# Edge attributes times attention on GpSimd; window base taken off on VectorE, loads of message rows in two queues

## The edit

In `messages` the product `ea * scaled` moves from VectorE, where it was two instructions of 256 columns, to GpSimd, as one instruction of 512 columns ahead of the scatter in each step. In `flow_sums` the subtraction moves from ScalarE to VectorE, as one tensor_scalar with the two operations subtract and multiply by -1. VectorE's step changes from one-hots, sum to subtraction, sum, one-hots. ScalarE's loop keeps only the issue of its half of the loads, each for its own group, with the same wait as SyncE's half (for the product four groups back).

```diff
--- before.py
+++ after.py
@@ -1830,7 +1830,7 @@
     H, O, SHIFTS = 256, 128, 7
     names = ("scaled", "z_ready", "z_copied", "bn1", "stats1", "std1", "recip1", "rstd1", "normed1", "turned",
              "hidden", "u_ready", "g_ready", "half", "comb", "bn2", "stats2", "std2", "rstd2", "centered", "gained",
-             "message", "places", "turns", "loads", "hots", "pass", "shift", "edge_steps")
+             "message", "places", "halves", "turns", "loads", "hots", "pass", "shift", "edge_steps")
     S = {n: core.sem(f"x3_{n}") for n in names}
     in_ = [core.sem(f"x3_loaded{h}") for h in range(4)]
     mask_in = [core.sem(f"x3_masks_loaded{h}") for h in range(4)]
@@ -1987,6 +1987,8 @@
 
         @block.gpsimd
         def _(pool):
+            pool.sem_inc(S["scaled"], CREDIT)
+
             def scatter(k):
                 pool.wait_ge(S["places"], k.done)
                 pool.wait_ge(S["message"], k.done)
@@ -2000,11 +2002,18 @@
                 for j in range(TG):
                     nc.gpsimd.dma_start(a.spare[h, j], a.pos[:, j:j + 1]).then_inc(sent[h], 16)
 
+            def scale(k):
+                pool.wait_ge(in_[k.h4], k.landed(10))
+                nc.gpsimd.tensor_tensor(scaled[:, k.h4, :], ea[:, k.h4, :], scaled[:, k.h4, :],
+                                        ALU.mult).then_inc(S["scaled"], 1)
+
             def step(at):
+                if at(2):
+                    scale(at(2))
                 if at(-3):
                     scatter(at(-3))
 
-            count = passes(pool, step, behind=3)
+            count = passes(pool, step, ahead=2, behind=3)
             for h in range(2):
                 pool.wait_ge(sent[h], count * (64 * IT2) + 64)
 
@@ -2133,17 +2142,10 @@
 
         @block.vector
         def _(dve):
-            for n in ("scaled", "hots", "z_copied", "bn1", "stats1", "recip1", "rstd1", "comb", "bn2", "stats2", "rstd2",
+            for n in ("hots", "z_copied", "bn1", "stats1", "recip1", "rstd1", "comb", "bn2", "stats2", "rstd2",
                       "centered", "gained"):
                 dve.sem_inc(S[n], CREDIT)
             tt, stt = nc.vector.tensor_tensor, nc.vector.scalar_tensor_tensor
-
-            def scale(k, part):
-                e = slice(part * GE // 2, (part + 1) * GE // 2)
-                dve.wait_ge(in_[k.h4], k.landed(10))
-                last = tt(scaled[:, k.h4, e], ea[:, k.h4, e], scaled[:, k.h4, e], ALU.mult)
-                if part == 1:
-                    last.then_inc(S["scaled"], 1)
 
             def place_rows(k):
                 dve.wait_ge(in_[k.h4], k.landed(10))
@@ -2228,7 +2230,7 @@
                     if not at(2):
                         dve.sem_inc(S["edge_steps"], 1)
                 if at(2):
-                    scale(at(2), 0)
+                    dve.sem_inc(S["halves"], 1)
                 if p:
                     moments(p, st2, mv2, "stats2")
                 if k:
@@ -2247,7 +2249,6 @@
                     nc.vector.reciprocal(rs2[:, p.h2, :], sd2[:, p.h2, :]).then_inc(S["rstd2"], 1)
                     center_and_gain(p, [3])
                 if at(2):
-                    scale(at(2), 1)
                     place_rows(at(2))
                 if p:
                     scale_and_offset(p)
@@ -2337,27 +2338,14 @@
 
             @block.scalar
             def _(act):
-                act.sem_inc(S["rel"], CREDIT)
-
-                def load(k):
+                def step(at):
+                    k = at(0)
+
                     act.wait_ge(S["sums"], k.back4)
                     act.dma_start(row[64:P, k.h4, :, :].rearrange("p j c -> p (j c)"),
                                   rows[k.span(1), 64:P].rearrange("a p f -> (a p) f")).then_inc(in_[k.h4], 16)
 
-                def relative(k):
-                    act.wait_ge(in_[k.h4], k.landed(2))
-
-                    act.wait_ge(S["hot"], k.back4)
-                    nc.scalar.activation(rel[:, k.h4, :], row[:, k.h4, :, H], ACT.Identity,
-                                         bias=a.baseB[:, k.span(1)], scale=-1.0).then_inc(S["rel"], 1)
-
-                def step(at):
-                    if at(0):
-                        relative(at(0))
-                    if at(3):
-                        load(at(3))
-
-                passes(act, step, ahead=3)
+                passes(act, step)
 
             @block.vector
             def _(dve):
@@ -2368,8 +2356,15 @@
                 nc.vector.tensor_copy(win[:], a.win0[:]).then_inc(s_win, 1)
                 dve.wait_ge(s_win, 3)
                 dve.wait_ge(s_init, 2)
-                for n in ("hot", "added"):
+                for n in ("rel", "hot", "added"):
                     dve.sem_inc(S[n], CREDIT)
+
+                def relative(k):
+                    dve.wait_ge(in_[k.h4], k.landed(2))
+
+                    dve.wait_ge(S["hot"], k.back4)
+                    nc.vector.tensor_scalar(rel[:, k.h4, :], row[:, k.h4, :, H], a.baseB[:, k.span(1)], -1.0,
+                                            ALU.subtract, ALU.mult).then_inc(S["rel"], 1)
 
                 def one_hots(k):
                     dve.wait_ge(S["rel"], k.done)
@@ -2390,9 +2385,11 @@
                     if at(-1):
                         begin = dve.value_load(win[0:1, at(-1).span(1)], min_val=0, max_val=NP - AWIN)
                     if at(2):
-                        one_hots(at(2))
+                        relative(at(2))
                     if at(-1):
                         add_sums(at(-1), begin)
+                    if at(2):
+                        one_hots(at(2))
 
                 count = dve.value_load(a.passes[0:1, 0:1], min_val=1, max_val=NBIN)
                 with dve.Fori(0, count) as p:
```

## The computation

```python
concat = jnp.concatenate([xn[col], xn[row]], axis=-1)
logits = jax.nn.leaky_relu(concat @ w_att + b_att, SLOPE)
flow_in = jnp.concatenate([xn[col], edge_attr], axis=-1)

def direction(mask, w1, b1, g1, be1, w2, b2, g2, be2):
    attn = _masked_softmax(logits, mask[:, None])
    h = attn * flow_in
    h = _block(h, w1, b1, g1, be1)      # relu(layernorm(h @ w1 + b1) * g1 + be1)
    h = _block(h, w2, b2, g2, be2)
    h = jnp.where(mask[:, None], h, 0.0)
    return jax.ops.segment_sum(h, row, num_segments=n)
flow_d2t = direction(row < col, ...)
flow_t2d = direction(row > col, ...)
```

## The kernel as it stood

| what | before |
| --- | --- |
| time, median of 3 runs | 7320.57 us (7316.58 to 7324.79) |
| profiled execution | 7343.05 us, span 7341.3 us |
| VectorE, TensorE, ScalarE, GpSimd busy | 68%, 73%, 30%, 45% of the span |
| scatter of the messages (L1995), 816 on GpSimd | 837.1 us busy, 1059.8 us idle before them |
| L2351, subtraction of the base, 204 on ScalarE | first starts at 6388.5 us, last at 7264.2 us |
| load of message rows from each queue, 132.0 KB | 2.6 us (SyncE's) and 3.0 us (ScalarE's) from issue to landing |

### Profiler output for the unedited kernel

One profiled execution on the slowest core, in us unless ns is written; L12 is line 12 of the kernel. 1 busy time (PEld: TensorE's weight loads), 2 busy tenths in 40 slices (PEclk: granted clock), 3 DMA queues, 4 the chain that ended last, 5 costly groups with the idle time before them and its releaser, 6 DMA issues. The chain is left out here.

```text
span 7341.3 us, 151131 instructions
## 1 busy us (share of the span) xinstructions
PE 5346.7 (73%) x39221; PEld 4522.2 (62%) x39221; DVE 4976.8 (68%) x18021; ACT 2182.0 (30%) x5581; POOL 3299.3 (45%) x3304
## 2 busy tenths in 40 slices
PE   4998998355555667877774594999999999744443
PEld 2777777244444436666662354999999989644443
DVE  4888887555555437777775686999999999722223
ACT  1000000100000010000000593877787777500000
POOL 1777775277777407777760001444444444300000
PEclk7999999665556658999997557999999999855555
DMA  1333333122222202222231233444444444322221
GB/s 54 88 83 87 86 88 65 27 62 62 63 63 63 38 11 62 64 66 66 66 60 39 80 88 74 125 125 125 124 125 125 125 125 124 89 62 62 62 61 49
DMA packets 405001, 571.18 MB, mean 78 GB/s; under 512 B 110481, under 2 KB 246218, under 8 KB 404830
## 3 DMA queue, kind: packets, MB, share of 16 engines
q1 hardware_dynamic: 244766, 287.21, 14.8%
q0 software_dynamic: 143872, 255.90, 13.8%
q10 hardware_dynamic: 16320, 27.59, 1.1%
HBM read 497.49 MB, written 72.78 MB: 78 GB/s over the span
## 5 line engine op out<-in xcount | busy, mean ns | idle before, releaser
L557 POOL DMA_INDIRECT e_rows<-table_dram,e_idx x1632 | 1598.3, 979 | 567.9 <-issue 507.3
L1995 POOL DMA_INDIRECT message_rows_dram<-x_row,x_pidx x816 | 837.1, 1026 | 1059.8 <-ACT x_row L2082 859.4
L770 POOL DMA_INDIRECT e_rows<-table_dram,e_idx x816 | 819.1, 1004 | 248.5 <-issue 246.0
L2045 PE MATMUL bank<-x_w,x_hid 128*128 128x128 f32 x6528 | 832.1, 276 | 5.8 <-ACT x_hid L2090 5.8
L2045 PEld LDWEIGHTS bank<-x_w,x_hid 128*128 128x128 f32 x6528 | 811.6, 192 | 24.9 <-ACT x_hid L2090 6.3
L813 PE MATMUL bank<-e_rows,e_hot 128*128 128x160 f32 x1632 | 456.4, 453 | 488.9 <-DMA e_rows<-table_dram,e_idx 242.6
L627 PE MATMUL bank<-e_hot,e_prod_v 128*96 128x96 f32 x4896 | 798.1, 273 | 0.0
L622 PE MATMUL bank<-e_hot,e_prod_s 128*128 128x128 f32 x3264 | 729.4, 307 | 69.0 <-DVE l_acc_x L690 44.7
L2327 PE MATMUL bank<-a_hot,a_row 128*128 128x128 f32 x1632 | 417.2, 437 | 484.4 <-DVE a_acc L2386 461.2
L577 ACT ACTIVATE e_hid<-bank 128x256 f32<-128x256 f32 x408 | 156.4, 383 | 1960.9 <-PE bank L600 1951.4
L669 DVE TENSOR_TENSOR e_prod_s<-bank,e_rows 128x128 f32<-128x128 f32 x1632 | 460.0, 282 | 377.2 <-DMA e_rows<-table_dram,e_idx 376.4
(11 more groups left out here) (400 smaller groups left out, 10635.7 us busy)
## 6 DMA issues: line engine op xcount, KB each, us to landing
x_ea<-in_attr64T SPq DMA_DIRECT2D x408, 128.0 KB
x_scaled<-attn_rows_dram SPq DMA_DIRECT2D x408, 128.0 KB
e_rows<-table_dram,e_idx POOLq DMA_INDIRECT x2448, 2.6
a_row<-message_rows_dram ACTq DMA_DIRECT2D x204, 132.0 KB, 3.0
a_row<-message_rows_dram SPq DMA_DIRECT2D x204, 132.0 KB, 2.6
e_attr<-in_attr64T SPq DMA_DIRECT2D x408, 64.0 KB
g_wide<-low_rows_dram SPq DMA_DIRECT2D x204, 128.0 KB, 3.0
x_attn_wide<-attn_rows_dram SPq DMA_DIRECT2D x408, 64.0 KB
```

What stands on the lines that cost most here:

```text
L557: nc.gpsimd.indirect_dma_start(rows[:, k.h4, j, :], None, t.table, bass.IndirectOffsetOnAxis(ap=idx[:, k.h4, j:j + 1], axis=0)).then_inc(r ...
L770: nc.gpsimd.indirect_dma_start(rows[:, k.h4, j, :], None, t.table, bass.IndirectOffsetOnAxis(ap=idx[:, k.h4, j:j + 1], axis=0)).then_inc(r ...
L1995: nc.gpsimd.indirect_dma_start(a.rows, bass.IndirectOffsetOnAxis(ap=pidx[:, k.h2, j:j + 1], axis=0), row[:, k.h2, j, :], None).then_inc(se ...
L2045: nc.tensor.matmul(o[:, s * O:(s + 1) * O], hid[:, s, c, e], w2[:, s, c, :], start=(j % 2 == 0 and s == 0 and c == 0), stop=False, skip_gr ...
```

## Timing with the edit

Faster: a run takes 7.8% less time than it did.

The changed kernel takes 6752.55 us (median, 6743.04 to 6752.76) against 7321.91 us before in the same comparison: ratio 0.922, 95% interval 0.9204 to 0.9236. That is 569 us less; 460 were forecast, and the time lies inside the range, 13 us from its lower end.

The account below looks back on a forecast made before the run. The sums were taken as bound by a closed ring, then by TensorE's 2.08 us product and the loads' ring. 7320.6 us less 445 (sums) and 15 (messages) gave about 6860 us, range 6740 to 6960.

Parts of the forecast that it names:

- a ring in the sums by source: Sums by source: product, load issue, subtraction, one-hots and addition wait in turn, about 4.3 us a group; opening it gains near 445 us.
- both links: Sums by source: the subtraction then waits only for the landing, and the addition goes ahead of the one-hots; no separate sizes.
- 2.1 us a group in the sums: Sums by source after the change: expected time of a group, 204 x 2.1 = 430 us, with TensorE's product at 2.08 us.
- a ring of some 6 us over three groups: Sums by source: product, load issue 0.5 us, landing 3.0 us, subtraction, addition, and the product three groups later.
- what a rising clock would add: Sums by source: a TensorE clock above the half clock would add a little to the gain; no figure given.
- the sum: Sums by source: 204 groups at 2.1 us make 430 us instead of 876, a gain near 445 us.
- slower landings at the higher rate: Loads of the sums: longer landings at the doubled rate would take some of the gain away; no figure given.
- took 15 us: Messages: gain expected from moving VectorE's 2 x 0.40 us a group to GpSimd.
- the most that could be had at 30 us: Messages: upper limit of the gain, as TensorE waited for VectorE only 19.5 us in 1200 us.
- two to three times had been estimated: Messages: GpSimd's product against VectorE's 0.81 us; it was to fit in GpSimd's about 5 us idle a group.
- The strongest way to a slower kernel: Messages: GpSimd's product holds VectorE up by over 2.5 us a group, eating the 460 us, about 7340 us; slower: chance 0.02.

## Looking back

### Why the prediction was right, and where its sizes were off

The forecast of about 6860 us was 107 us too high. Some 70 us of that lie in the sums and 34 us in the messages, both to the same side, and the time is inside the range of 6740 to 6960 us by 13 us.

**The main cause: a ring in the sums by source was opened.** Before, in every group of that stage, ScalarE's queue put the subtraction of the base behind a load that waited for the last product; the one-hots waited for the subtraction; and VectorE made the one-hots ahead of the addition that frees the bank for TensorE. Product, load issue, subtraction, one-hots and addition stood end to end, 4.30 us a group. After the change a group takes 1.76 us, and the stage 358 us instead of 873: 515 of the 569 us. The forecast said this, and it held. With the messages' part of the change alone, the sums stayed at 872 us.

**Which half of it did the work: either one.** With VectorE's order alone changed (addition first), and the subtraction still on ScalarE behind the waiting load, the stage took 433 us. With subtraction and loads alone moved, and the one-hots still ahead of the addition, it took 411 us. So either half alone gives 439 or 462 of the 515 us, and they do not add up: a ring is opened by breaking one of its links. These gains include TensorE's clock, which rose in both runs (0.50 before, 0.78 to 0.83 with the order alone, 0.80 to 0.95 with the move alone). The forecast named both links, and did not say that one would bring most of the gain. The subtraction's own length matters little: it takes 0.23 us on VectorE and took 0.30 us on ScalarE.

**Where the forecast was short: 2.1 us a group in the sums.** It was worked out with TensorE's product (the eight matmuls of a group) at 2.08 us, the half clock of the profile before. That was taken as a limit by itself and as a term in a ring of some 6 us over three groups: product, issue and landing of a load, subtraction, addition, product. The step that failed is that a duration of the waiting kernel was carried over. With less waiting TensorE was granted 0.97 to 1.00 of full speed in the stage (0.50 before), which is 2.4 GHz instead of 1.2 GHz, and the product took 1.13 us. On the mean of 185 groups in the middle of the stage, the ring of the changed kernel is 5.3 us over three groups: 0.18 us from the end of a product to the issue of a load, 3.31 from the issue to the subtraction, 0.26 from there to the addition, 0.29 for the addition, 0.10 to the product and 1.17 for the product. With 2.08 us in the last place it would be 6.2 us, 2.07 us a group: the 2.1 of the forecast. The forecast called what a rising clock would add "a little"; it was most of the 70 us that the stage gave beyond the sum. It also allowed for slower landings at the higher rate, and these did not come. The Trainium skill, page "TensorE: Matmul & The Clock Gate", section "What's actually happening", has an idle array at 1.2 GHz and a busy one at 2.4 GHz; the trace agrees, with 0.50 granted while TensorE sat waiting about 2.2 to 2.6 us in each group of 4.3 us, and up to 1.00 with waits of about 0.4 to 1.0 us.

That this ring sets the 1.76 us was shown by letting the landing close a ring of four groups: VectorE worked one group ahead and not two, a group took 1.53 us, the waits for landings fell from 113 to 43 us, and the same loads went at 175 GB/s instead of 153. So neither the bytes nor VectorE's own work had set the time.

**The messages: right in kind, too small.** The forecast took 15 us and put the most that could be had at 30 us, because TensorE's matmul rows showed 19.5 us of waiting for VectorE in 1200 us, all of it ahead of the product that brings in the mask and the layernorm's gains (the gains' product). The stage gained 49 us, and the kernel with this part alone 0.64% (interval 0.47% to 0.81%). The term was mis-sized by its row: the weight loads of the same line had sat idle for 45.1 us, 11.5 us after the change, and these 34 us in 1200 us are 52 us over the stage. A short wait costs more than its matmul row shows, because the row counts idle time only from the end of the record before it: that record lasts 0.27 us, where the next matmul otherwise starts 0.11 us after its start. From start to start, the distance to the gains' product fell from 0.35 to 0.12 us on the mean (0.63 us in a group whose row shows a wait of 0.36), which is 0.23 us a group or 47 us over the stage. The windows say the same: in one and the same 400 us TensorE finished 2906 matmuls instead of 2824.

**GpSimd's product costs nothing there.** It takes 1.28 us, 1.6 times VectorE's two halves of 0.40 us; two to three times had been estimated. With the product left out altogether the messages took 1792 us, with it 1793 us, and the kernel 0.922 of the time before either way. The strongest way to a slower kernel that the forecast named, GpSimd holding VectorE up by over 2.5 us a group, did not come about (its figures did not agree either: 2.5 us in 204 groups are 510 us and not 460): VectorE's larger operations (0.27 us and more) were as long as before within 1%. With 0.8 us a group taken off VectorE, TensorE is busy for all of a 400 us window at 8.83 us a group, so a further relief of VectorE should bring nothing here; that was not run.

### What to carry to other kernels

Where several engines each sit idle in turn, write down the ring: who waits for whom, over how many groups, with queue order counted as a wait. Its length divided by its groups is the time of a group, and one broken link is enough to move to the next ring. Put what frees a buffer or bank ahead of what prepares a later group, and keep a computation out from behind a load that waits. When the waits go, take TensorE's durations from a busy stretch of the same kernel, and read its waits from the distances between starts and from the matmuls finished in a window, not from the idle time of the matmul rows alone.

### What was not expected of the hardware

GpSimd and VectorE held each other up where both read several tiles of SBUF at once: GpSimd's product of edge attributes and attention (`scaled`), and VectorE's operation that makes the one-hot rows (`hots`). It shows at the start of the messages, where both are released by the same landed loads. The timeline of the changed kernel there:

```profile
4473.32 0.74 DVE L2152 SCALAR_TENSOR_TENSOR x_hots<-x_dst_wide,x_node,x_attn_wide 64x512 f32<-64x512 f32 x1 [13.72 <-DMA x_hots<-mask_rows_f_dram]
4473.38 1.81 POOL L2007 TENSOR_TENSOR x_scaled<-x_ea,x_scaled 128x512 f32<-128x512 f32 x1 [14.28 <-DMA x_hots<-mask_rows_f_dram]
...
4476.71 1.85 DVE L2152 SCALAR_TENSOR_TENSOR x_hots<-x_dst_wide,x_node,x_attn_wide 64x512 f32<-64x512 f32 x1 [2.65 <-DMA x_hots<-mask_rows_f_dram]
4476.76 1.27 POOL L2007 TENSOR_TENSOR x_scaled<-x_ea,x_scaled 128x512 f32<-128x512 f32 x1 [1.57 <-DMA x_hots<-mask_rows_f_dram]
```

In the first pair GpSimd's product takes 1.81 us instead of 1.28, in the second VectorE's operation takes 1.85 us instead of 0.74: one of the two is stretched by most of the part of the other that it overlaps (0.53 us of 0.68, and 1.11 of 1.27). In both pairs VectorE's record starts first, by 0.05 us, so the start does not tell which of the two will wait. No other of the 204 `hots` operations took over 0.76 us, and with GpSimd's product left out, the longest took 0.744 us. In the steady part of the stage the two do not meet:

```profile
5401.73 1.27 POOL L2007 TENSOR_TENSOR x_scaled<-x_ea,x_scaled 128x512 f32<-128x512 f32 x1
...
5406.33 0.73 DVE L2152 SCALAR_TENSOR_TENSOR x_hots<-x_dst_wide,x_node,x_attn_wide 64x512 f32<-64x512 f32 x1
```

The Trainium skill, page "GPSIMD Engine Reference", section "Key points", says that GpSimd shares its SBUF interfaces with VectorE and contends with its instructions that have two SBUF inputs; the first two pairs agree. That the product costs nothing here goes with the 3.3 us between its end and the start of `hots` in the steady part; what it would cost if they met in every group was not tried.

Landings did not get slower with the rate: the loads of the sums took 2.6 us (SyncE's queue) and 3.0 us (ScalarE's) to land both at 62 GB/s before and at 153 GB/s after.
